# Edge softmax: the three products of a unit issued behind one set of waits, with the row transposes moved to the units without sums

**Profile.** How to read it: one execution, slowest core, us unless ns; L and a number is a source line. 1 busy time by engine, 2 the same in 40 slices (tenths; PEclk the granted TensorE clock), 3 DMA queues, 4 the chain that set the end, 5 groups by cost and what they waited for, 6 DMA issues and landing times. The chain is left out here.

```text
span 2864.6 us, 23949 instructions
## 1 busy us (share of the span) xinstructions
PE 1821.0 (64%) x6027; PEld 1026.5 (36%) x6027; DVE 1757.0 (61%) x2543; ACT 989.8 (35%) x2013; POOL 2160.5 (75%) x2183
## 2 busy tenths in 40 slices
PE   1899999999999999991222223365566634343444
PEld 0454554455455455541112122233333322222222
DVE  2999999999999999992555444322222222222222
ACT  0666666666666666660000000000000001111111
POOL 5688888888888888856777777577777777777774
PEclk9999999999999999999999999965655555555556
DMA  4322111111111111100112112111111012223221
GB/s 145 94 83 68 31 31 31 31 31 30 23 31 31 31 31 31 29 13 12 20 21 21 21 21 21 32 13 13 14 15 13 14 28 69 83 73 87 68 76 52
DMA packets 192260, 113.23 MB, mean 40 GB/s; under 512 B 137789, under 2 KB 169202, under 8 KB 191102
## 3 DMA queue, kind: packets, MB, share of 16 engines
q1 hardware_dynamic: 128374, 91.62, 11.9%
q0 software_dynamic: 63200, 19.82, 6.3%
q10 hardware_dynamic: 552, 0.27, 0.0%
HBM read 72.02 MB, written 39.52 MB: 39 GB/s over the span
## 5 line engine op out<-in xcount | busy, mean ns | idle before, releaser
L403 POOL DMA_INDIRECT x_all<-in_x,src_t x392 | 377.2, 962 | 138.0 <-issue 124.9
L1002 POOL DMA_INDIRECT ag_tab<-ag_all,row_t x392 | 388.1, 990 | 119.5 <-issue 119.2
L989 POOL DMA_INDIRECT stage_all<-a_tab,g_all x392 | 369.9, 944 | 136.4 <-issue 119.2
L761 POOL DMA_INDIRECT g_all<-f_tab,src_t x392 | 374.7, 956 | 119.8 <-issue 119.8
L418 POOL DMA_INDIRECT f_tab<-f_all,row_t x392 | 384.5, 981 | 99.6 <-issue 95.9
L547 PE MATMUL p_e<-rows,wts 17*128 17x512 f32 x392 | 402.9, 1129 | 70.1 <-ACT al L480 70.1
L542 PE MATMUL p_hb<-rows,wts 16*128 16x512 f32 x392 | 404.5, 1133 | 1.1 <-ACT rows L464 0.8
L551 PE MATMUL p_wm<-rows,wts 17*128 17x512 f32 x392 | 401.5, 1125 | 0.5 <-DVE e L608 0.5
L561 PEld LDWEIGHTS p_f<-out_sum,ratio 128*128 128x128 f32 x1568 | 341.8, 330 | 154.6 <-issue 154.6
L561 PE MATMUL p_f<-out_sum,ratio 128*128 128x16 f32 x1568 | 352.3, 375 | 10.1 <-ACT f_all L498 7.3
L777 PE MATMUL h_pt<-ident,stage_all 128*17 128x128 f32 x392 | 91.4, 413 | 386.9 <-DVE stage_all L302 386.9
(11 more groups left out here) (130 smaller groups left out, 3116.9 us busy)
## 6 DMA issues: line engine op xcount, KB each, us to landing
mask_b<-mask_d SPq DMA_DIRECT2D x49, 512.0 KB, 4.0
ag_tab<-zeros SPq DMA_DIRECT2D x8, 1568.0 KB, 8.0
x_all<-ag_tab SPq DMA_DIRECT2D x24, 512.0 KB, 4.2
f_tab<-none_rows SPq DMA_DIRECT2D x8, 833.0 KB, 8.6
x_all<-f_tab SPq DMA_DIRECT2D x24, 272.0 KB, 3.1
x_all<-in_x,src_t POOLq DMA_INDIRECT x392, 2.4
f_tab<-f_all,row_t POOLq DMA_INDIRECT x392
g_all<-f_tab,src_t POOLq DMA_INDIRECT x392, 2.4
```

The costliest lines, as they stand in the source:

```text
L403: pool.indirect_dma_start(x_all[:, k, :], None, x, bass.IndirectOffsetOnAxis(ap=src_t[:, k:k + 1], axis=0)) \
L761: pool.indirect_dma_start(g_all[:, k, :], None, f_tab[0:N, :], bass.IndirectOffsetOnAxis(ap=src_t[:, k:k + 1], axis=0)) \
L989: pool.indirect_dma_start(stage_all[:, k, F:LK], None, a_tab, bass.IndirectOffsetOnAxis(ap=g_all[:, k, F:XW].bitcast(i32), axis=0)) \
L1002: pool.indirect_dma_start(ag_tab, bass.IndirectOffsetOnAxis(ap=row_t[:, k:k + 1], axis=0), ag_all[:, k, :], None) \
```

**Timings so far.**

- median of 3 runs: 2871.61 us (2869.0 to 2875.58)
- profiled execution, its own time: 2867.22 us
- span of that execution's trace: 2864.6 us
- busy over the span: PE / DVE / ACT / POOL: 64% / 61% / 35% / 75%
- busy in 300 to 1200 us, in the softmax: PE / DVE / ACT / POOL: 857.2 / 900.0 / 611.6 / 742.2 us

**Computes.**

```python
w_m = (efeat @ W_msg + b_msg).reshape(E, in_f, -1)
w_a = (efeat @ W_attn + b_attn).reshape(E, in_f, -1)
h_src = feat[src][:, :, None]
e1 = w_m * h_src
e2 = w_a * h_src
seg_max = jax.ops.segment_max(e2, dst, num_segments=N)
ex = jnp.exp(e2 - seg_max[dst])
denom = jax.ops.segment_sum(ex, dst, num_segments=N)
attn = ex / denom[dst]
ft = jax.ops.segment_sum(e1 * attn, dst, num_segments=N)
return ft.sum(axis=1)
```

**Patch.** In `products`, all waits stand ahead of the first matmul, and one marker increments in place of three. The transposes of an item's first chunk move from TensorE's turn u = 1 to u = 2 of the item before, and their copy on ScalarE from turn 2 to 3. The transposes of the second chunk move from TensorE's turn u = 2 of the item before to u = 0 of the item itself, and their copy from ScalarE's turn 3 of the item before to turn 0 of the item itself, ahead of `copy_hb(g + 1)`.

```diff
@@ ScalarE, in the loop over g @@
                     if u == 0 and i + 1 < NI:
                         stage_ef(i + 1)
-                    if u >= 2 and i + 1 < NI:
-                        copy_rows(i + 1, u - 2)
+                    if u == 3 and i + 1 < NI:
+                        copy_rows(i + 1, 0)
+                    if u == 0 and 1 <= i < NI:
+                        copy_rows(i, 1)
                     if g + 1 < NG:
                         copy_hb(g + 1)
@@ TensorE, products(g) @@
                     pe.wait_ge(rows_done, Q * i + q + 1)
                     if g > 0:
                         pe.wait_ge(hb_done, g)
-                    pe.sem_inc(gate, 1)
-                    nc.tensor.matmul(p_hb[:, :], wts[H0:SK, cols], rows[H0:SK, i % 2, q, :], start=True, stop=True).then_inc(hb_ready, 1)
+                        pe.wait_ge(e1_done, g)
                     if g >= 2:
                         pe.wait_ge(dneg_done, g - 1)
                         pe.wait_ge(dpos_done, g - 1)
-                        pe.sem_inc(gate, 1)
+                    pe.sem_inc(gate, 1)
+                    nc.tensor.matmul(p_hb[:, :], wts[H0:SK, cols], rows[H0:SK, i % 2, q, :], start=True, stop=True).then_inc(hb_ready, 1)
                     nc.tensor.matmul(p_e[:, g % 2, :], wts[0:EK, cols], rows[0:EK, i % 2, q, :], start=True, stop=True).then_inc(wa_ready, 1)
-                    if g > 0:
-                        pe.wait_ge(e1_done, g)
-                        pe.sem_inc(gate, 1)
                     nc.tensor.matmul(p_wm[:, :], wts[M0:M0 + EK, cols], rows[M0:M0 + EK, i % 2, q, :], start=True, stop=True).then_inc(wm_ready, 1)
@@ TensorE, in the loop over g, after products(g + 1) @@
                     if u == 1 and 0 <= i - 1 < NI:
                         sums(i - 1, 0)
-                    if u == 1 and i + 1 < NI:
+                    if u == 2 and i + 1 < NI:
                         transposes(i + 1, 0)
-                    if u == 2 and i + 1 < NI:
-                        transposes(i + 1, 1)
+                    if u == 0 and 1 <= i < NI:
+                        transposes(i, 1)
                     if u == 3 and 0 <= i - 1 < NI:
                         sums(i - 1, 1)
```

**Forecast.** VectorE was taken to bound the softmax. Stalls of 0.8 us (turn 0) and 0.1 us (turn 3), with a push of up to 0.3 us, were put at 1.0 us an item, 48 us over 48 items: 2919 us, range 2899 to 2938.

**Effect.** Run time went up by 1.5%.

The changed kernel takes 2912.9 us (median of 4 runs, 2911.15 to 2916.94) against 2870.3 us (median of 4 runs, 2864.43 to 2875.58) of the kernel before: slower by 42.6 us. The ratio is 1.0152, with a 95% interval of 1.0139 to 1.0166; it is taken over all the runs and need not equal the quotient of the two medians.

The account below looks back on a forecast made before the run.

Parts of the forecast that it names:

- e2_in: VectorE's product of `p_e` by `hb`: expected to wait for the `hb` copy, 0.8 us in turn 0, 0.1 in turn 3.
- VectorE bounds the stage, so TensorE's shorter work buys nothing: Softmax: VectorE is busy in all 300 us, so TensorE's shorter work gains nothing and every new VectorE wait adds time.
- In turn 0 the chain from `e1_in`: Turn u = 0, up to `e2_in`: chain 4.5 us against VectorE's room of 3.7 us, a stall of 0.8 us.
- In turn 3 the products wait for the first chunk's row copy: Turn u = 3: products wait for the first chunk's copy; `hb` copied at 614.05 against 613.98, 0.1 us of stall.
- The sums behind the late group push the next one: Turn u = 3: the late products also push the sums behind them, and the next group, by up to 0.3 us.
- Together 1.0 us for an item, 48 us: Whole kernel: both stalls and the push together cost 1.0 us for an item, 48 us over 48 items.
- The rival by which the time would not change: Transposes slip in beside the products, ScalarE's copies come within VectorE's slack: 2872 us; chance of within 0.2% is 0.06.
- The other fear: TensorE: lower load might cost granted clock, then 1.00, and lengthen every group; no size or separate chance given.

**Why the prediction was right.**

The main cause of the 42.6 us: the moved row copies make the copy of `hb` late, and VectorE, fully busy in the softmax before, then waits for it twice in every item of four units (u = 0 to 3; turn u is an engine's pass for unit u). In turn 0 the row copy stands ahead of the `hb` copy in ScalarE's fixed order, and itself waits for transposes just issued: 0.65 us. In turn 3 the row copy stands behind the reciprocal and releases the next unit's products late: 0.36 us. VectorE's idle time in front of `e2_in`, its product of `p_e` by `hb`, grew from 4.7 us in the whole kernel before to 53.9 us. With the `hb` copy put ahead of the row copy in turn 0 the kernel took 2881.2 us, and with the row copy of turn 3 also put ahead of the reciprocal 2872.0 us, although the transposes stayed where the change had put them and the products stayed grouped.

- **VectorE bounds the stage, so TensorE's shorter work buys nothing.** Right. TensorE's busy time fell from 285.7 to 201.1 us in a stretch of 300. With the products grouped but no transposes or row copies moved it fell to 205.5, VectorE stayed busy all the time, and the kernel took 2872.2 us, ratio 1.0000 (0.9988 to 1.0011). The Trainium skill, "TensorEngine Tiling (Array Packing)", Key Properties, says that different tiles of the array can load weights and multiply in parallel. This trace agrees: three products that read partitions 0, 32 and 64 on take 2.1 us together, and in the kernel before one by itself takes 2.04 us.
- **In turn 0 the chain from `e1_in` (VectorE's product of `p_wm` by `hb`, which frees the next unit's products) through products, transposes, row copy and `hb` copy takes 4.5 us, against 3.7 us of VectorE's other work: a stall of 0.8 us.** Right in mechanism, a little large in size. From the end of `e1_in` at 610.99 the `hb` copy ends at 615.41, 4.4 us later; VectorE's other work took 3.8, and the stall is 0.65 us.
- **In turn 3 the products wait for the first chunk's row copy: 0.1 us.** Right in mechanism, too small: 0.36 us. The chain was timed well: from the end of the row copy (605.47) to the end of the `hb` copy (608.30) it took 2.8 us, as forecast. What was missed is that VectorE's other work in that turn shrank: the centring step of the layer norm fell from 0.62 to 0.28 us, so `e2_in` could have come 0.34 us earlier and waited instead. That part of the stall is a gain that could not be used, and with the stall of turn 0 mended the kernel was only 11 us slower than before.
- **The sums behind the late group push the next one by up to 0.3 us.** This step failed for the change as made: the push is nil. In the kernel after, the sums end at 611.23 and the next group starts at 611.21, 0.22 us after `e1_in` ends; one unit on, with no sums near it, the distance is 0.21 (617.90 to 618.11). It shows only with the transposes and row copies moved and the products ungrouped: there the products of turn 3 start 0.15 us apart, the sums end 0.50 us after `e1_in` (615.44 to 615.94), the second stall is 0.86 us and the kernel takes 2926.6 us.
- **Together 1.0 us for an item, 48 us.** The two stalls do add up to 1.0 us (0.65 and 0.36), but with some luck: turn 0 was put 0.15 too high, turn 3 about 0.26 too low, and about 0.1 was kept for the push that did not come. The stage up to the last ratio of GpSimd grew by 44.6 us (its start moved from 1297.9 to 1342.5). The idle times give 53.9 - 4.7 = 49.2 us. After a wait the usual overlap of two VectorE instructions, 0.09 us (L628 at 606.75 for 0.67, the next at 607.33), is lost too: an estimate of 2 x 48 x 0.09 = 8.6 us. Against that the centring step took 26.5 - 13.8 = 12.7 us less. The sum is 45 us. So the forecast of 48 is near the measured 42.6 partly because two terms that it left out, 8.6 and -12.7 us, largely cancel. The two profiled executions differ by 49.7 us in all; the 5 us behind the stage lie within the scatter of the runs (2864.4 to 2875.6 us for the kernel before).
- **The rival by which the time would not change**, transposes slipped in beside the products early enough, did not come about: the transposes start as the products end, and ScalarE idles 2.49 us for them. **The other fear**, that less load on TensorE costs clock, did not come true either: the granted clock stayed at 1.00 from 300 to 1200 us.

Why the centring step took 0.62 us before is read from overlaps and was not tested by a run of its own. It reads two tiles in SBUF, as does GpSimd's ratio product (n and rec). Where the two overlap broadly, it is long: in the kernel before the ratio runs from 609.67 to 610.94, and the centring step from 610.49 to 611.11, ending 0.17 us after it.

```profile
609.67 1.27 POOL L427 TENSOR_TENSOR ratio<-n,rec 128x512 f32<-128x512 f32 x1
...
610.49 0.62 DVE L274 SCALAR_TENSOR_TENSOR l_cc<-l_sm,x_all 128x128 f32<-128x128 f32 x1
```

In the kernel after, the ratio has ended by 603.34, and the centring step at 604.74 takes 0.28 us. It holds throughout: in the kernel before 38 of the 49 centring steps are long, and each of them starts while a ratio runs and ends 0.16 us after it, while the other eleven, ten begun outside a ratio and one 0.12 us before its end, take at most 0.29 us. In the kernel after none of the 49 starts during a ratio, and none takes more than 0.29. The Trainium skill, "SBUF — State Buffer", Who interferes with whom, says that a VectorE instruction with two SBUF inputs contends with a GpSimd instruction that reads SBUF, and that the port pair which they share is an exclusive lock, with the order of issue deciding who blocks; these rows fit that, with the ratio first. What shifts the ratio's place in the turn is left open. It was elsewhere with both stalls or with that of turn 3 alone, and back with both removed.

**What to carry to other kernels.**

Where one engine is busy all the time, look at what feeds it, not at the busiest-looking neighbour: cutting TensorE's busy time by 28% was by itself worth nothing. Before an instruction is moved on an engine with a fixed order, ask what stands behind it, and count the chain from the bounding engine and back to it against that engine's other work; a few hundred ns too much are paid in every round. Ask also what the moved copy releases: one that comes late delays everything behind it, though nothing in its own queue is held up. A copy that waits for something just issued goes behind the copy that the bounding engine wants next.

**What the runs showed of the hardware that was not expected.**

A 128x128 VectorE step with two SBUF inputs took 0.62 us beside a GpSimd product and 0.28 us away from it, so a change of timing elsewhere made VectorE's own work 0.34 us shorter for an item. Three products on TensorE with waits and markers between them started 0.15 us apart where the first had been held for a row copy and TensorE was free (610.07, 610.22 and 610.37, with the transposes and row copies moved and the products ungrouped). In the same kernel they started within 0.01 us where they had queued behind the sums (615.87, 615.87 and 615.88), and so they did where all waits stand ahead of the first (611.21, 611.21 and 611.22 in the kernel after). That spacing was the start of a stall 0.2 us longer in every item.
